# Combining three query projections on TensorE and ScalarE in an attention stage

### Which function is being tuned?

```python
xn = _layernorm(x, axis=-1)
x = x + _L1_attn_ref(xn, Wk, Wv, Wq, Wp, bp) + _L1_ffn_ref(xn, ...)
...
k = x @ Wk
v = x @ Wv
q = jnp.einsum('btc,qcd->bqtd', x, Wq)
wei = jnp.einsum('bqtd,bsd->bqts', q, k) * scale
wei = jnp.where(causal, wei, -jnp.inf)
wei = jax.nn.softmax(wei, axis=-1)
out = jnp.einsum('bqts,bsd->btqd', wei, v)
out = out.reshape(b, t, -1)
return out @ Wp + bp
```

### What was edited?

A matrix low_rows, the identity with each row scaled by q_m, is made once. For queries 0, 1 and 2 ScalarE makes the rounded copy in qtmp as before; PE then adds low_rows times that copy to the projection in PSUM, and ScalarE copies the result to qs. VectorE's stack is left for the key and query 3. Further, the turn of x (its transpose) for tiles from 2 on moves from p_a to p_o and from step 4 to 5, its split from 5 to 6; the choice of experts, their ranks and slots move to later steps, and so does one of the four additions of outputs; scores and maxima of pair 5 stand ahead of the output and the residual, and those of 7 ahead of the turn and division of sums; the copy of the values stands ahead of the first exponential; and in the last tile the odd heads' shifted scores go to p_s, which is free there. The diff, with its context cut:

```diff
@@ -1161,6 +1161,7 @@
         ident_r = sb("ident_r", [P, P], F32R)
+        low_rows = sb("low_rows", [P, P], F32R)
         wp_raw = sb("wp_raw", [NQ * DH, D])
@@ -1257,6 +1258,8 @@
                     nc.vector.tensor_copy(ident_r[:], ident[:])
+                    dve.wait_ge(s_bits, 7)
+                    nc.vector.tensor_scalar(low_rows[:], ident[:], q_m[:, 0:1], None, ALU.mult)
                 if i == 4:
@@ -1359,22 +1362,23 @@
             WID = {b: T - P * b for b in range(J)}
-            QUERIES = (1, 2, 0)
-            FORMS = ("k", "q1", "q2", "q0", "q3")
+            QUERIES = (0, 1, 2)
+            FORMS = ("k", "q0", "q1", "q2", "q3")
             def from_tile(place):
 ...
             LATE = range(2, N)
-            ADD_AT = [from_tile({t: NQ * (t - 3) + s for t in range(3, N)}) for s in (4, 6, 6, 7)]
+            ADD_AT = [from_tile({t: NQ * (t - 3) + s for t in range(3, N)}) for s in (4, 6, 7, 7)]
             ROOT_AT = from_tile({t: NQ * (t - 2) for t in LATE})
             REFINE_AT = from_tile({t: NQ * (t - 2) + 1 for t in LATE})
-            TURN_AT = from_tile({t: NQ * (t - 2) + 4 for t in LATE})
-            SPLIT_AT = from_tile({t: NQ * (t - 2) + 5 for t in LATE})
+            TURN_AT = from_tile({t: NQ * (t - 2) + 5 for t in LATE})
+            SPLIT_AT = from_tile({t: NQ * (t - 2) + 6 for t in LATE})
             LAST_OF = {g: group[-1] for g, group in enumerate(GROUPS1) if g > 0}
-            LOWER_AT, EXP_AT, CHOOSE_AT, RANK_AT, TAKE_AT, SLOTS_AT = [
-                {(t - 1, s): g for g, t in LAST_OF.items()} for s in (2, 3, 4, 5, 6, 7)]
+            LOWER_AT, EXP_AT, CHOOSE_AT, RANK_AT, TAKE_AT = [
+                {(t - 1, s): g for g, t in LAST_OF.items()} for s in (2, 3, 6, 7, 7)]
+            SLOTS_AT = {(t, 0): g for g, t in LAST_OF.items()}
             RANK_AT[0, 0], TAKE_AT[0, 1], SLOTS_AT[0, 4] = 0, 0, 0
             def bank_uses(n, s):
@@ -1394,13 +1398,13 @@
                     uses.append(("m", f))
+                return uses
+
+            def side_uses(n, s):
+
+                uses = []
                 if (n, s) in TURN_AT:
                     uses.append(("x", TURN_AT[n, s]))
-                return uses
-
-            def side_uses(n, s):
-
-                uses = []
                 if (n, s) in RANK_AT:
@@ -1449,6 +1453,22 @@
+            def turned(t):
+
+                return p_a if t < 2 else p_o
+
+            def turned_filled(eng, t):
+                if t < 2:
+                    bank_filled(eng, "x", t)
+                else:
+                    side_filled(eng, "x", t)
+
+            def turned_used(eng, t):
+                if t < 2:
+                    bank_used(eng, "x", t)
+                else:
+                    side_used(eng, "x", t)
+
             def form_number(what, f):
@@ -1456,25 +1476,32 @@
             def projected(what):
                 return p_a[:] if what in ("k", "q3") else p_s[:, int(what[1]) * T:(int(what[1]) + 1) * T]
+
+            PARTS = 2 * len(QUERIES)
             def form_filled(eng, what, f):
 ...
                 else:
-                    eng.wait_ge(s_pp, HALF * f - f + QUERIES.index(int(what[1])) + 1)
+                    eng.wait_ge(s_pp, PARTS * f + int(what[1]) + 1)
             def form_used(eng, number):
+
                 what, f = FORMS[number % len(FORMS)], number // len(FORMS)
 ...
                 else:
-                    eng.wait_ge(s_ppd, HALF * f - f + QUERIES.index(int(what[1])) + 1)
+                    eng.wait_ge(s_pp, PARTS * f + len(QUERIES) + int(what[1]) + 1)
             def score_bank(u, k):
 ...
                 return b, ((0,), (1,), (0, 1))[k], (b + 1) * P
+
+            def shifted_banks(n, hd):
+
+                return p_s if n == N - 1 and hd % 2 == 1 else p_st
             def half_cols(j):
@@ -1572,16 +1599,19 @@
                     def turn_rows(t):
-                        claim("x", t)
+                        if t < 2:
+                            claim("x", t)
+                        else:
+                            claim_sums("x", t)
                         pe.wait_ge(norm1.s_xn, J * (t + 1))
                         for j in range(J):
-                            last = nc.tensor.transpose(p_a[:, half_cols(j)], xn[:, t * J + j, :], ident[:])
-                        last.then_inc(s_pa, 1)
+                            last = nc.tensor.transpose(turned(t)[:, half_cols(j)], xn[:, t * J + j, :], ident[:])
+                        last.then_inc(s_pa if t < 2 else s_vf, 1)
                     def values_and_logits(f):
                         claim_sums("vl", f)
-                        pe.wait_ge(s_pah, f * (len(FORMS) + 1) + 2)
+                        pe.wait_ge(s_pah, 3 * f + 2)
                         picked = ident[:].rearrange("p (h c) -> p h c", h=2)[:, :, 3 * DH + 2:3 * DH + 2 + VL // 2]
@@ -1589,7 +1619,7 @@
                     def project(what, f):
-                        bank_used(pe, "x", f)
+                        turned_used(pe, f)
                         if what == "k":
@@ -1602,15 +1632,22 @@
+                    def lower_queries(q, f):
+
+                        pe.wait_ge(s_ppd, PARTS * f + q + 1)
+                        nc.tensor.matmul(projected(f"q{q}"), low_rows[:], qtmp[:, form_number(f"q{q}", f) % 2, :],
+                                         start=False, stop=True, skip_group_check=True).then_inc(s_pp, 1)
+
                     def scores(f, u):
 ...
                             bank_used(pe, "k", f)
-                            pe.wait_ge(s_ppd, (HALF - 1) * (f + 1))
                         if u == NQ - 2:
 ...
                                 pe.wait_ge(s_mx, 3 * (f * NQ + u - 1) + k + 1)
+                            else:
+                                pe.wait_ge(s_ppd, PARTS * f + len(QUERIES) + k + 1)
                             b, heads, w = score_bank(u, k)
@@ -1644,7 +1681,12 @@
                     def shifted(n, hd):
-                        if n * NQ + hd > 0:
+                        p_st = shifted_banks(n, hd)
+                        if n == N - 1 and hd == 1:
+                            pe.wait_ge(s_qm, N * HALF)
+                        elif n == N - 1 and hd > 1:
+                            pe.wait_ge(s_ex, n * NQ + hd - 1)
+                        elif n * NQ + hd > 0:
                             pe.wait_ge(s_ex, n * NQ + hd)
@@ -1699,6 +1741,9 @@
                                 project("k", f)
+                            if s == 1 and front:
+                                for q in QUERIES:
+                                    lower_queries(q, f)
                             shifted(n, s)
@@ -1730,16 +1775,15 @@
                                 weigh(n, 0)
+                                if front:
+                                    scores(f, 5)
                                 if back:
                                     output(n - 1)
-                                if front:
-                                    scores(f, 5)
                             if s == 5:
 ...
                                     scores(f, 6)
+                                    scores(f, 7)
                                 turn_sums(n, 0)
-                                if front:
-                                    scores(f, 7)
                             if s == 6 and front:
@@ -1756,6 +1800,8 @@
                     turn_b()
+                    for q in QUERIES:
+                        lower_queries(q, 0)
                     project("q3", 0)
@@ -1805,8 +1851,8 @@
                     def x_high(t):
-                        bank_filled(act, "x", t)
-                        nc.scalar.activation(x_hi[:, t % XB, :], p_a[:], ACT.Copy).then_inc(s_xh, 1)
+                        turned_filled(act, t)
+                        nc.scalar.activation(x_hi[:, t % XB, :], turned(t)[:], ACT.Copy).then_inc(s_xh, 1)
                     def high(what, f):
@@ -1817,7 +1863,12 @@
                         else:
-                            nc.scalar.activation(qtmp[:, number % 2, :], projected(what), ACT.Copy).then_inc(s_pah, 1)
+                            nc.scalar.activation(qtmp[:, number % 2, :], projected(what),
+                                                 ACT.Copy).then_inc(s_pah if what == "q3" else s_ppd, 1)
+
+                    def store_queries(q, f):
+                        act.wait_ge(s_pp, PARTS * f + len(QUERIES) + q + 1)
+                        nc.scalar.activation(qs[:, f % 2, q, :], projected(f"q{q}"), ACT.Copy).then_inc(s_ppd, 1)
                     def store_values(f):
@@ -1843,7 +1894,7 @@
                             act.wait_ge(s_pv, 2 * (n - 1) + hd // HALF + 1)
-                        nc.scalar.activation(ex[:, hd // HALF, hd % HALF, :], p_st[:, 0:5 * T // 2], ACT.Exp,
+                        nc.scalar.activation(ex[:, hd // HALF, hd % HALF, :], shifted_banks(n, hd)[:, 0:5 * T // 2], ACT.Exp,
                                              scale=SCALE).then_inc(s_ex, 1)
                     def sums(n, half):
```

(40 more changed lines are left out.)

### Where does the old version spend its time?

One profiled execution on the slowest core, in us unless ns is written; L12 is line 12 of the kernel. 1 busy time (PEld: TensorE's weight loads), 2 busy tenths in 40 slices (PEclk: granted clock), 3 DMA queues, 4 the chain that ended last, 5 costly groups with the idle time before them and its releaser, 6 DMA issues. The chain is left out here.

```text
span 924.8 us, 13805 instructions
## 1 busy us (share of the span) xinstructions
PE 733.7 (79%) x4541; PEld 572.9 (62%) x4541; DVE 599.1 (65%) x1631; ACT 462.5 (50%) x689; POOL 473.7 (51%) x552
## 2 busy tenths in 40 slices
PE   3554877844999999938987978989898976999970
PEld 2552555633999998935654655656656644899870
DVE  4767699961583345658569697878877721555682
ACT  3322799762555555425354454446355453666630
POOL 1475777773454588857305777563033030006775
PEclk9999899875999999979998899788799996999995
DMA  9991111112444455554201111110000001225552
GB/s 324 343 293 35 51 48 45 49 45 78 137 138 153 150 169 170 153 136 110 72 1 35 52 54 53 36 49 24 1 24 23 2 23 57 92 92 159 159 161 81
DMA packets 71361, 89.60 MB, mean 97 GB/s; under 512 B 25208, under 2 KB 39040, under 8 KB 71168
## 3 DMA queue, kind: packets, MB, share of 16 engines
q1 hardware_dynamic: 59008, 63.59, 21.7%
q0 software_dynamic: 12288, 25.19, 9.3%
HBM read 43.40 MB, written 45.35 MB: 96 GB/s over the span
## 5 line engine op out<-in xcount | busy, mean ns | idle before, releaser
L312 POOL DMA_INDIRECT x_rows<-xn,a_index x128 | 134.4, 1050 | 71.3 <-issue 38.4
L312 POOL DMA_INDIRECT x_rows<-xn,b_index x64 | 62.3, 974 | 158.3 <-DVE b_index L266 140.6
L320 POOL DMA_INDIRECT got<-y_rows,a_index x128 | 122.7, 959 | 35.7 <-issue 34.4
L1060 PEld LDWEIGHTS e_p_y<-e_wd,e_g 128*128 128x128 f32 x1120 | 135.5, 191 | 5.6
L1060 PE MATMUL e_p_y<-e_wd,e_g 128*128 128x128 f32 x1120 | 135.9, 275 | 0.0
L1846 ACT ACTIVATE ex<-p_st 128x1280 f32<-128x1280 f32 x64 | 79.0, 1234 | 90.1 <-PE p_st L1661 90.1
L320 POOL DMA_INDIRECT z_got<-y_rows,b_index x64 | 64.3, 1004 | 104.1 <-DMA y_rows<-e_yr 87.4
L1969 DVE TENSOR_REDUCE mxs<-p_s 128x1 f32<-128x512 f32 (+2 forms) x192 | 103.1, 594 | 13.7 <-PE p_s L1619 13.6
L1082 ACT ACTIVATE e_xh<-e_p_x 128x512 fp32r<-128x512 f32 x70 | 41.8, 598 | 124.9 <-PE e_p_x L1030 124.9
L1130 DVE TENSOR_TENSOR e_yr<-e_p_y,e_wd 128x512 f32<-128x512 f32 x70 | 48.3, 691 | 72.8 <-PE e_p_y L1060 72.8
L1654 PE MATMUL p_st<-qs,kz 128*128 128x512 f32 (+3 forms) x256 | 77.9, 405 | 12.9 <-ACT ex L1846 12.9
(11 more groups left out here) (338 smaller groups left out, 1741.0 us busy)
## 6 DMA issues: line engine op xcount, KB each, us to landing
e_xt<-x_rows SPq DMA_DIRECT2D x70, 256.0 KB, 2.9
y_rows<-e_yr SPq DMA_DIRECT2D x70, 256.0 KB, 2.1
x_rows<-zeros SPq DMA_DIRECT2D x1, 6144.0 KB, 22.1
x_rows<-zeros SPq DMA_DIRECT2D x1, 5888.0 KB, 19.3
xres<-in_L_attn_x_dram SPq DMA_DIRECT2D x8, 256.0 KB, 4.6
up<-in_L_ffn_w_dram SPq DMA_DIRECT2D x1, 2048.0 KB, 28.4
x_rows<-xn,a_index POOLq DMA_INDIRECT x128
got<-y_rows,a_index POOLq DMA_INDIRECT x128, 2.5
```

The lines of the kernel that those rows point to most:

```text
L312: pool.indirect_dma_start(out=x_rows, out_offset=bass.IndirectOffsetOnAxis(ap=r.index[:, k, kk:kk + 1], axis=0), in_=xn[:, k, :], in_offse ...
L320: pool.indirect_dma_start(out=dst, out_offset=None, in_=rows, in_offset=bass.IndirectOffsetOnAxis(ap=r.index[:, k, kk:kk + 1], axis=0)).th ...
L1060: last = nc.tensor.matmul(p_y[:, i % 2, j * P:(j + 1) * P], g[:, i % 2, c, j * P:(j + 1) * P], wd[:, i % DOWNS, c * D:(c + 1) * D], start= ...
```

### How long did it take before?

| what | value |
|---|---|
| time, median of 3 runs | 926.76 us (920.06 to 927.16) |
| the profiled execution's own time | 926.52 us |
| its span | 924.8 us |
| PE busy | 733.7 us, 79% |
| PE weight loads | 572.9 us, 62% |
| DVE busy | 599.1 us, 65% |
| ACT busy | 462.5 us, 50% |
| POOL busy | 473.7 us, 51% |
| exponentials (L1846), 64 of them | 79.0 us busy, 90.1 us idle before them, for PE |
| row maxima (L1969), 192 of them | 103.1 us busy, 13.7 us idle before them |

### Faster or slower?

Faster: a run takes 2.5% less time than it did.

The kernel after takes 901.73 us (median of 4 runs, 900.44 to 905.33) against 926.96 us before (4 runs, 920.06 to 929.95): ratio 0.9752, 95% interval 0.9714 to 0.979, so 2.5% faster. The profiled execution took 901.57 us, its span is 899.8 us against 924.8.

What follows compares the result with a forecast made beforehand. No engine is full; the order in which engines release each other sets the tile. From 926.8 us it took 9 for four middle tiles, 5 for the last and 1 for the other tiles: 912 us, between 902 and 925.

Steps and rivals of the forecast that it cites:

- What bounds the tile: Middle attention tile, 41.00 us: no engine is full; the order in which the engines release each other sets the time.
- the shared bank: Middle tiles: the turn of x leaves the bank for which PE waited 2.42 us.
- The first scores 0.8 us later in each tile: Start of each tile: ACT's copies and PE's short products, standing ahead of the shifted scores, delay the first scores 0.8 us.
- Four middle tiles at 2.3 us, 9 together: Middle attention tiles: net gain of 2.3 us a tile, 9 us in four tiles.
- the removals: Middle tiles: 2.22 us of DVE work gone; residual, choice of experts and turn of x moved out of the way.
- the first, sixth and seventh tile: First waits for POOL's fetches, the others have little of the effect: 0 to 1 us gained together.
- The last tile, 5 us: Last attention tile: shifted scores alternating between two sets of banks save 5 us.
- five waits of TensorE: Last tile: PE's waits for an exp before writing the next head's scores, about 1 us each, overlapped, come to 5 us.
- The way to the other side, 940 us: Slower case: 2.5 us lost in each of seven tiles, clock no better, last tile gives only 4; over 1% slower 0.09.
- the chain of copies and products: Slower case, before the scores: ACT, PE, ACT in turn; with the ranks' new place costs 2.5 us in each of seven tiles.
- the ranks behind the placing: Slower case: DVE waits before its additions for ranks behind PE's placing of maxima; part of the 2.5 us a tile.

### Why was the prediction right in direction and short in size?

The prediction was 912 us with a range of 902 to 925 and 0.70 for faster by over 1%. The measured 901.73 us is faster as forecast, and lies at the very low end of the range, 0.3 us under it (the ratio 0.9752 gives 904.0 us, 2.0 inside it): 14.8 us were forecast, and the kernel gave 25.2.

**The main cause.** Of the 25.0 us between the profiled executions, 17.7 come from the seven tiles before the last and 10.5 from the last tile and what follows it, less 3.2 us lost before the first exponential. In the tiles two things had to come together. The order of steps 4 to 7 shortened VectorE's way from the maxima of pair 0 to those of pair 6 from 21.24 to 18.39 us; the low rows, taken over by TensorE and ScalarE, kept the way from there to the next tile's pair 0 at 19.07 us (19.76 before) although the choice of experts and the split of x had moved into it. With the low rows alone the kernel took 930.59 us, 3.6 more than before. With the new order and the new last tile but VectorE's stacks kept, it took 917.83 us, when the last tile alone gives 914.02. With all of it, 901.73. The seven tiles by themselves say the same: they took 277.97 us before, 279.63 with the low rows alone, 278.63 with the new order and last tile but without the low rows, and 260.29 with all of it. Neither half pays; the two together do: the order takes work out of one stretch of VectorE's queue and puts it into the other, where in the old order VectorE had waits of 0.62, 0.47 and 0.72 us around its stacks, so that to take them away only made it wait longer. In the new order it goes from the ranks to the first maxima without a gap, and the three stacks, put back there, cost 2.1 us, and 1.25 more behind them, where TensorE waited and came back at half the clock.

**What bounds the tile: right.** I said that no engine is full and that the releases set the tile. VectorE was busy 32.6 of 41 us, and yet what stood in its queue ahead of the maxima of pair 6 was in TensorE's way. Putting only the choice of experts (1.2 us) back ahead of pair 6 made the kernel 916.92 us. The wait of 2.42 us, which I had put down to the shared bank, ended when VectorE had split x, and that split stood in its queue behind the choice of experts and an addition of outputs. With the turn of x put back in that bank, and its split (0.66 us) back ahead of pair 6, the kernel took 904.18 us, which is not clear of 901.73, and TensorE had no wait for the split: in the new order, at least, the bank itself costs nothing.

**The first scores 0.8 us later in each tile: right in sign, half the size.** They start 0.41 us later after the tile's first exponential (6.60 against 6.19 us), and the third exponential is 0.48 us later (13.19 against 12.71).

**Four middle tiles at 2.3 us, 9 together: mis-sized.** They gave 16.8 us, 4.2 each. My sum for one tile was 2.1 us for the removals, 1 us for the clock, less 0.8 us for the later scores. Tile 4, from which I had taken it, shows each term: the split of the maxima into high and low parts begins 19.08 us after the third exponential before and 16.66 after, 2.4 us for the removals; the third exponential itself is 0.5 us later; and from the split to the next tile's first exponential it took 9.19 us before and 7.61 after, 1.6 us for the clock and what else lies there. Together 3.5 us (40.98 to 37.46), against 2.3. So all three terms were too small in gain or too large in cost, the clock's by the most. That the last one is the clock's is supported by a kernel with the choice of experts put back ahead of pair 6: its tiles of the same code took 40.33 us where the clock fell and 38.77 where it stayed, 1.56 us apart. The rest is that tiles 1 and 2 of the kernel before were 1.2 to 1.6 us longer than the two after them; they came down to the same 37.5 us, which I had not counted at all. For the first, sixth and seventh tile I had put 0 to 1 us together, and they gave 0.9.

**The granted clock: a gain only where VectorE is ahead.** In tile 4 of the kernel before TensorE waited 2.42 us in step 5 and then ran for about 10 us at the lower level, 1.2 GHz; in the kernel after its wait there is 1.29 us and tiles 1 to 6 run at the upper level, 2.4 GHz, throughout. The Trainium skill (TensorE: Matmul & The Clock Gate, section Part 1: The HAM clock gate) says that the throttled clock is the default state and that activity lifts it, with just two levels; the trace agrees, its short windows read 0.50 or 1.00 away from the changes, and it comes back to 1.00 behind 10 us in which TensorE was nearly always busy. But the clock is not the cause by itself: with 16 idle products put into that wait, and all else as before, the kernel took 930.58 us. The clock stayed there, the way from the maxima of pair 6 to the next tile's pair 0 went from 19.76 to 18.74 us, and TensorE then waited 2.45 us for VectorE's stacks and its clock fell in that place, which cost 2.0 us.

**The last tile, 5 us: half of what it gave.** I counted five waits of TensorE of about 1 us for an exponential. The stretch from its first to the end of its last exponential fell from 23.89 to 15.56 us, and what follows it by 2.2 us. I had not counted that the clock (0.85 there) would come back to 1.00: the last weighing alone took 3.78 us before and takes 2.36. How much of the 8.3 us is the clock's and how much the waits' no run separates. Alone, this part gave 10.0 us by the ratio 0.9892.

**What I left out: the start.** The three products and six copies also stand before the first tile. From the turn of the first tile's x to the first exponential it takes 54.15 us after and 52.76 before, 1.4 us; with the low rows alone it took 56.16 us. In all four kernels that have the low rows it takes 54.10 to 56.16 us, in the four that lack them 52.61 to 52.79, so this cost is theirs. The other 1.8 us of the loss lie ahead of this stage. There the turn starts at 411.92 to 413.04 us with the low rows and at 410.98 to 411.75 without; whether that is scatter or the change, no run shows. It was luck for the number that this term was left out while the two big ones were too small: without the 3.2 us the time would have been about 898.5 us, well under the range.

**The way to the other side, 940 us.** It put the danger in the chain of copies and products and in the ranks behind the placing. VectorE does wait 1.4 us for the ranks in each tile, but the additions, the key's stack and the slots behind it end 0.6 us after the first of the scores are complete, so that they delay the maxima by no more than that. Had VectorE kept its stacks, the danger would have been real: 2.1 us in each tile.

Not tried alone: the maxima of pair 5 ahead of the residual, those of pair 7 ahead of the division, and the early copy of the values. From the maxima of pair 0 to those of pair 5 it took 16.13 us before and 14.32 after, which is 1.8 of the 2.85 us by which the way to pair 6 became shorter, so these may hold 1 to 2 us a tile; that is read from the traces, not shown by a run.

### What carries over to other kernels?

When several engines take turns at a tile, find the engine whose queue has no gap ahead of a mark of the cycle for which the others wait, and price a change by what it puts into or takes out of that stretch, not by its busy total: the same 2.2 us of VectorE work in a tile were worth nothing in one order of the queue (930.59 without them against 926.95 us) and 16 us in the other (901.73 against 917.83). Test the parts of a change together as well as alone, since here the low rows alone lose and the new order without them draws. And before trusting in TensorE's clock, ask whether the engine that releases it next can keep up; else the idle time and the slow clock only change places.

### What was not expected of the hardware?

TensorE's clock fell to the lower level after idle times of 2.42, 2.45 and 2.60 us, and, with VectorE's stacks kept in the new order, after two of 1.19 and 1.61 us, 4 us apart. It stayed up after one of 1.29 us, after one of 1.79 us, and after 0.79 and 0.45 us close together. Once lost it stayed at 0.50 for 3.5 to 10.5 us although TensorE was nearly always busy in most of these stretches. The same idle time does not always bring it down: with the choice put back TensorE waited 2.60 to 2.62 us in each of tiles 1 to 4, and the clock was 0.96 in three of them and 1.00 in the fourth; with the idle products one wait of 3.01 us left it at 1.00. A fast tile can be followed by a slow one (38.91 us, then 42.21, in unchanged code, when only the last tile was changed): a faster TensorE ended the first tile 2.1 us sooner, VectorE reached the next first maxima only 1.0 us sooner, and the second tile paid the difference. So a single tile is a poor measure of what a full clock is worth.
